# Token tiles and weight stages from step 20 on, every 7.5 steps, with 65 maximum pieces ahead of the steps

### Which function is being tuned?

```python
xn = layernorm(x)
# branch 1, inside each token: 16 heads against 16 heads
q, k, v = (xn @ Wq.T, xn @ Wk.T, xn @ Wv.T)        # (l, 16, 16) each
A = softmax(where(causal16, einsum('blhd,blgd->blhg', q, k), -inf))
attn = einsum('blhg,blgd->blhd', A, v)
# branch 2, a transformer block
h = rms(xn) * w_ln1
q, k = rope(h @ wq + bq, h @ wk + bk); v = h @ wv + bv
ctx = softmax(causal(q k^T / 4)) v                 # 16 heads over 2048 tokens
y = xn + ctx @ wo
h = rms(y) * w_ln2
y = y + top2_of_8_experts(h) + sigmoid(h @ w_sh_eg) * shared_expert(h)
return x + attn + y
```

### Which lines change?

Tile and stage n begin at step 20 + 15 n / 2, rounded down. The pieces are dealt to the first 20 steps at a rate of 1.44 where it was 1.2; the steps from 20 on keep 1.2. By this 65 pieces are ahead of the first step. The stores of a stage come 15 steps after its beginning, where it was 16. The order inside a tile and the number of instructions in the tiles and stages stay.

```diff
-            owed += RATE * share[gap] * 4 * (CH - first_key_column(s))
+            owed += (RATE if s >= TOKENS_FROM else RATE_ALONE) * share[gap] * 4 * (CH - first_key_column(s))
...
-RATE = 1.2
+RATE, RATE_ALONE = 1.2, 1.44
+TOKENS_FROM = 20
...
+def token_step(n):
+    return TOKENS_FROM + 15 * n // 2
+
 def split_step(n, after):
-    return 35 * n // 4 + after
+    return token_step(n) + after
...
-OUT_AT = {split_step(n, 16): n for n in range(NIC)}
+OUT_AT = {split_step(n, 15): n for n in range(NIC)}
...
-        A_STEPS_PER_4 = 35
...
-            base = t * A_STEPS_PER_4 // 4
+            base = token_step(t)
...
-                if next_a < NT and s == (next_a - 1) * A_STEPS_PER_4 // 4:
+                if next_a < NT and s == token_step(next_a - 1):
```

### What did one profiled run look like?

The page is one execution under the profiler, slowest core; times in us unless marked ns, Lnnn a source line. Parts: engine busy times, 40 slices in busy tenths (PEclk is TensorE's granted clock), DMA queues, the critical chain, the costliest instruction groups (busy, mean ns, idle before and its releaser), DMA issues.

```text
span 935.3 us, 16076 instructions
## 1 busy us (share of the span) xinstructions
PE 825.8 (88%) x4908; PEld 540.2 (58%) x4909; DVE 666.4 (71%) x1416; ACT 475.0 (51%) x781; POOL 543.2 (58%) x609
## 2 busy tenths in 40 slices
PE   4699568999899997999989999999979999999991
PEld 3577444455445544545444544445558888888881
DVE  8667479988798886898778876865544566555544
ACT  3345300465566563655555666676652443366650
POOL 7957442179678893968868889765040532343432
PEclk9989868999999998999999999999999999999996
DMA  6256899215333397232995202140669800233318
GB/s 227 91 183 221 169 198 131 50 34 164 121 121 111 98 185 186 88 107 87 193 184 164 74 20 70 62 122 36 203 205 228 216 24 29 85 105 100 102 55 269
DMA packets 97401, 119.68 MB, mean 128 GB/s; under 512 B 15335, under 2 KB 78890, under 8 KB 96170
## 3 DMA queue, kind: packets, MB, share of 16 engines
q1 hardware_dynamic: 93918, 110.32, 45.2%
q0 software_dynamic: 3408, 8.43, 2.6%
HBM read 57.66 MB, written 61.71 MB: 128 GB/s over the span
## 4 chain that ended last, share of the span: by engine, by line
PE 37%; issue 24%; POOL 23%; DVE 6%; DMA 6%; ACT 2%; SPq 2%; POOLq 0%; DVEq 0%; ACTq 0%
POOL qkp L921 7%; POOL avp L958 4%; PE o L1852 3%; PE st L1836 3%; PE mx L1741 3%; DVE mxp L1381 3%; POOL avp L940 3%; DMA ain<-sa 2%; PE pg L1932 2%; POOL mraw L979 1%; PE pu L1921 1%; PE pg L1933 1%; PE pg L1934 1%; POOL aout L958 1%; PE pg L1679 1%
## 5 line engine op out<-in xcount | busy, mean ns | idle before, releaser
L1159 ACT ACTIVATE pt<-st 128x1024 f32<-128x1024 f32 (+3 forms) x320 | 273.8, 893 | 159.6 <-PE st L1841 80.8
L1381 DVE TENSOR_REDUCE mxp<-mx 128x1 f32<-128x512 f32 (+1 forms) x468 | 288.1, 662 | 71.4 <-PE mx L1741 51.2
L1741 PE MATMUL mx<-ks,qs 128*128 128x512 f32 (+3 forms) x640 | 238.4, 426 | 22.2 <-DVE stl L1316 9.6
L1836 PE MATMUL st<-qs,ks 128*128 128x512 f32 (+3 forms) x640 | 192.6, 386 | 20.8 <-ACT pt L1159 19.4
L1741 PEld LDWEIGHTS mx<-ks,qs 128*128 128x128 f32 x640 | 117.7, 198 | 147.1 <-DVE mxp L1381 89.4
L1852 PE MATMUL o<-pt,v 128*17 128x512 f32 (+3 forms) x1280 | 149.2, 538 | 0.0
L1836 PEld LDWEIGHTS st<-qs,ks 128*128 128x128 f32 x640 | 111.5, 192 | 54.8 <-ACT pt L1159 39.1
L940 POOL TENSOR_TENSOR avp<-aexp,ain 128x256 f32<-128x256 f32 (+1 forms) x64 | 80.0, 1282 | 62.6 <-ACT aexp L1199 62.6
L921 POOL TENSOR_TENSOR qkp<-ain 128x256 f32<-128x256 f32 (+1 forms) x64 | 97.4, 1557 | 21.8 <-DMA ain<-sa 21.7
L958 POOL TENSOR_TENSOR avp<-avp 128x128 f32<-128x128 f32 (+2 forms) x144 | 93.1, 677 | 0.0
L1046 POOL DMA_INDIRECT yrows<-xin,rows x39 | 38.3, 982 | 70.2 <-ACT xin L1251 70.2
(11 more groups left out here) (260 smaller groups left out, 1624.2 us busy)
## 6 DMA issues: line engine op xcount, KB each, us to landing
hrows<-pad SPq DMA_DIRECT2D x17, 1032.0 KB, 9.0
mraw<-wmoe SPq DMA_DIRECT2D x17, 384.0 KB, 4.2
wsp<-mhi SPq DMA_DIRECT2D x17, 384.0 KB, 6.2
wsp<-mraw SPq DMA_DIRECT2D x17, 384.0 KB, 7.5
sa<-asb SPq DMA_DIRECT2D x16, 384.0 KB, 3.1
ain<-sa SPq DMA_DIRECT2D x16, 384.0 KB, 3.2
rows<-hrows SPq DMA_DIRECT2D x39, 129.0 KB
qs<-sq SPq DMA_DIRECT2D x18, 256.0 KB
```

Source lines behind the costliest of these rows:

```text
L1159: act.activation(pt[:, s % 2, pr, :, off:CH], st[pr][:, :, off:CH], ACT.Exp).then_inc(exped, 1)
L1381: dve.tensor_reduce(mxp[:, u % 2, r, pairs[0]:pairs[-1] + 1, e, k0 // CH], bank[:, 0:w * len(pairs)].rearrange("p (s k) -> p s k", k=w), A ...
L1741: last = pe.matmul(bank[:, n * w:(n + 1) * w], qs[g % 2][:, pair, e, q0:q0 + P], ks[g % 2][:, pair, k0:k0 + w], start=n == 0, stop=not dia ...
L1836: last = pe.matmul(st[pr][:, e, off:CH], ks[g % 2][:, pr, kb * P:(kb + 1) * P], qs[g % 2][:, pr, e, c * CH + off:(c + 1) * CH], start=True ...
```

### What were the times without the change?

| what | value |
|---|---|
| time, median of 3 runs | 935.49 us (934.3 to 937.74) |
| profiled execution: its own time, its span | 937.1 us, 935.3 us |
| TensorE matmul busy | 825.8 us (88%) |
| VectorE busy | 666.4 us (71%) |
| GpSimd busy | 543.2 us (58%) |
| ScalarE busy | 475.0 us (51%) |
| score matmuls of the pieces (mx, L1741) | 640, together 238.4 us busy |
| raw weights (mraw from wmoe), issue to landing | 4.2 us |
| ScalarE's rounding (mhi) waiting for raw weights | 18.9 us, 5 times, longest 7.7 us |
| granted TensorE clock, mean | 0.961 |

### What was predicted before the run?

From step 20 on, the loop through raw weights, rounding and GpSimd (25.7 us against 25.3 offered) was to bind. Front -3 us plus stalls +9 us gave +6 us: 941 us, range 929 to 955.

### Faster or slower?

Slower: a run takes 4.0% more time than it did.

The changed kernel takes 972.05 us (median of 4, 966.92 to 975.73), the kernel before 936.37 us in the same comparison: a ratio of 1.0402, 95% interval 1.0348 to 1.0456. It is 4% slower. The profiled execution after has its own time of 966.92 us, the shortest of the four, and a span of 965.1 us, 29.8 us over the span of before (965.1 - 935.3), where the medians differ by 35.7 us.

The account below looks back on a forecast made before the run.

Parts of the forecast that it names:

- -3 us for the pieces: Front: 7.4 us removed ahead, about 5.2 us added in the first 20 steps, perhaps 1 us of TensorE's gaps gone.
- +9 us for the spacing: From step 20 on: about 0.6 us of stall a tile over 15 tiles, chiefly where steps are short.
- both terms: Front, about -3 us, and stalls of tiles from step 20 on, 9 us; together +6 us.
- The first term: Pieces ahead of the first step: VectorE sets the pace at 0.53 us a piece, so fourteen fewer remove 7.4 us.
- What 7.5 steps offer: From step 20 on: at 3.38 us a step, the new tile spacing offers 25.3 us.
- GpSimd's round: From one weighting to the next: 23.9 us, its margin shrinking from 5.6 us to 1.4 us.
- the raw-weight loop: SyncE's wait for a tile's end, raw load, ScalarE's split, exponentials, GpSimd to tile end: 25.7 us, just over 25.3.
- The other side: Whole kernel: GpSimd keeps up, shorter run-ahead and fewer early gaps gain 5 us, 930.5 us; faster by over 0.5%: chance 0.25.

### Why the prediction failed: slower as forecast, but 972 us where it gave 941 and at most 955

**Main cause.** The spacing of tiles and weight stages costs 30 us of the 36: with the old run-ahead and only the tiles and stages moved the kernel took 965.42 us against 934.98, and with only the pieces moved 942.94. The prediction added -3 us for the pieces and +9 us for the spacing; alone they measured +8 and +30. That the change came out slower was forecast, but by a sum in which both terms missed. A tile came every 8.75 steps with about 4 us of slack, in which GpSimd stood waiting for the exponential; at 7.5 steps 2.5 us were left. A late load then stops ScalarE or VectorE, which work in order, and through them TensorE: in a trace at the new spacing, with the rounding later and the tiles' work lightened, a token tile's load that GpSimd waited 11.23 us for made ScalarE wait 7.95 us and TensorE 6.47 us. At the old spacing, with the same lighter work, one that it waited 8.27 us for left GpSimd 7.52 us to spare.

**The run-ahead.** The prediction took 7.4 us away because 14 fewer pieces run ahead of the first step, added 5.2 us for them in the first steps, and 1 us of filled gaps: -3 us. The first term failed. The first step's matmul began 0.7 us earlier and no more (170.66 us where it was 171.38), since it needs the row maxima of its unit, whose transfer landed at 170.6 us (169.9 with the pieces alone moved); TensorE stood idle for 6.25 us and then ran the first steps at 1.2 GHz. The 14 pieces came on top: by step 20 4.8 us were lost in the trace, the slow first steps included, and the run with the pieces alone moved took 8 us more. A shorter busy stretch had been taken for a shorter path, without a look at the transfer that ends beside it. VectorE was full there, but what it did was not what the first step waited for last.

**What 7.5 steps offer.** The prediction read 3.38 us a step from nine tiles in the middle of the trace, so 25.3 us for a tile. These nine tiles hold stops of their own and leave out the last, shorter steps: from step 105 to 140 the kernel before needed 3.0 us a step (517.67 to 622.76 us). Over steps 20 to 140 it was 391.2/120 = 3.26 us, which offers 24.4 us, and TensorE's own work in them is 361.7/120 = 3.01 us, 22.6 us in 7.5 steps. This term was mis-sized. Where steps are short it is less still: from step 115 to 140 one took 2.95 us before, and 7.5 offer 22.1 us.

**How long the loops are.** GpSimd's round from one weighting to the next was put at 23.9 us, and that was right: 23.8 us after, in a round with hardly a wait. But the margin of 1.4 us that the prediction gave it is 0.6 us on average (24.4 - 23.8) and is gone in the steps that offer 22.1 us. About half of the loss lies there: in one trace each, steps 115 to 140 took 86.2 us after and 73.8 us before. With only the tiles and stages moved they took 85.6 us, with only the pieces moved 74.2 us, and with GpSimd's work lightened in the changed kernel 80.2 us. That GpSimd's round is what binds there is not shown, since single traces scatter: the lighter work at the old spacing took 79.4 us. The loop over the end of a tile, the raw weights and the rounding was put at 25.7 us, with a raw load of 4.2 us, where one among the loads of a group's q and k took 10.9 us. A tile took 416.8/16 = 26.05 us on average; this is the period that came out and no measured length of that loop. Against 24.4 us it is 1.6 us lost in each of 16 spacings, 25.6 us, where the prediction had 0.6 us in 15 and 9 us in all.

**That the raw-weight loop is the one that binds.** It bound, but not alone. With the rounding moved behind the exponential the changed kernel took 965.77 us, some 6 us less than 972.05; with 3.0 us less of GpSimd's work in each tile 962.65; with both 956.32; with 1.3 us less of VectorE's as well 951.73. The first two and the last of these gains stand close to the noise; the gain of the two edits together does not. The same lighter work at the old spacing, with the rounding where it was, took 934.96 us against 934.41. So the loss is one of slack on several in-order paths, and no single one of those eased gave back most of it. How the last 9 us over the kernel with the pieces alone moved (942.94) divide is open. The trace points to the loads of a group's operands q and k (its stacks), among which GpSimd waited 11.23 us for a token tile's load: steps 55 to 60 took 29.4 us there and 22.8 us before. No run moved these loads.

**A term that was missing.** 8.6 us of the 25.6 are not idle time: TensorE's matmuls from step 20 to 140 took 370.25 us where they took 361.66, at a mean granted clock of 0.97 where it was 0.99. Behind stops and gaps the granted clock was at half in places, and part of the work was done at 1.2 GHz. The Trainium skill ("TensorE: Matmul & The Clock Gate", Part 1, on the HAM clock gate) describes the same two levels, the lower as the default, which activity releases; the trace agrees, with 0.50 granted at 170 to 175 us behind a gap of 6.25 us, and 1.00 at 185 to 200 us.

**The other side.** The strongest way to a faster kernel, 930.5 us, rested on the earlier first step and on a GpSimd that keeps up. Neither came about, and the range up to 955 us left no room for both terms to miss in the same direction, as they did.

### What carries over to other kernels?

Before engines that work in order are laid out more tightly, compare the length of each loop (buffer free, load, rounding, exponential, buffer free) with what the short steps of the stretch offer (here 22.1 us against a round of 23.8 us), and not with an average step that holds the present stops; the slack itself can be read from how long the side engine waits for its turn (here 4.0 us a tile before, 2.5 after). Work taken from ahead of a start saves only as much as the next thing that the start waits for allows, here a transfer queued behind the next group's loads, which left 0.7 us of 7.4 us. A stop of the matmul engine can cost more than its length: behind one of 7.16 us, which ended at 500.78 us, the granted clock was 0.62 on average from 500 to 505 us.

### What did the runs show of the hardware that was not expected?

The clock was also low behind short stops. In the run with later rounding and lighter GpSimd the longest wait of TensorE between steps 20 and 140 was 4.0 us, on a transfer, and the longest on VectorE 2.9 us; the mean granted clock was 0.96 all the same, and the matmuls took 370.08 us against 361.66 before. At 415.32 us TensorE had waited 1.57 us for VectorE, and the granted clock of 415 to 420 us was 0.70 on average. Not every such stop had this: behind a wait of 1.67 us at 638.62 us the clock of 635 to 645 us was 1.00. TensorE's timeline and the window of the first, in that run:

```profile
415.32 0.51 PE L1751 MATMUL mx<-ks,qs 128*128 128x512 f32 x1 [1.57 <-DVE mxp L1391]
```

```profile
415.00:420.00 5.00, 4.60 (x18) 2.03 (x18) 3.71 (x8) 1.32 (x2) 0.93 (x2) 0.70 0.08 20
```
